# Rest pairs of the first layer as squares made once for all chunks, and another layout of kinds in layer 2

## What was changed

The rest pairs are now the squares of fields 0 to 11. They are multiplied, rounded and subtracted once, for all chunks, in a layout of 96 partitions (12 fields x 8 stretches of two chunks), stored to two DRAM tensors, and read back chunk by chunk into one tile of 76 rows (lo, hi, hi) by three small transfers. The rest has a kind R of its own with no work on VectorE, ScalarE and GpSimd in chunks 1 to 15. The kinds of layer 2 are laid out anew in chunks 1 to 14. The fields of a chunk are seven tiles instead of eight.

```diff
-E, S, D = "E", "S", "D"
-KINDS = ("DSES", "SDESSDSSES", "SSDSSESESS")
-
-KINDS_ODD = ("DSES", "SDSSESSDES", "SDSSESDESS")
-KINDS_LAST = ("SDES", "SDSSSSSDES", "DSESESDSSD")
+E, S, D, R = "E", "S", "D", "R"
+KINDS = ("DSER", "SDESSDSSES", "SDSSDSSEDS")
+
+KINDS_ODD = ("DSER", "SDSSESSDES", "SDSSDSSEDS")
+KINDS_LAST = ("SDER", "SDSSSSSDES", "DSESESDSSD")
 KINDS_FIRST = ("EEEE", "EEEEEEESEE", "EESEESESES")
...
+            def store_rest():
+                sp.wait_ge(rest_hi_ready, 1)
+                sp.dma_start(rest_hi, rest_hi_made.bitcast(fp32)).then_inc(rest_stored, 16)
+                sp.wait_ge(rest_lo_ready, 1)
+                sp.dma_start(rest_lo, rest_lo_made.bitcast(fp32)).then_inc(rest_stored, 16)
+
+            def load_rest(c):
+                if c == 1:
+                    sp.wait_ge(rest_cleared, 1)
+                    sp.wait_ge(rest_stored, 2 * 16)
+                else:
+                    sp.wait_ge(rest_used, c - 1)
+                j, half = divmod(c, 2)
+                for first, part in ((0, rest_lo), (BLOCK, rest_hi), (2 * BLOCK, rest_hi)):
+                    rows = part.rearrange("(f j) t x -> j f (t x)", j=8)[j, :, half * COLS:(half + 1) * COLS]
+                    sp.dma_start(rest_tile[first:first + REST, :].bitcast(fp32), rows).then_inc(rest_loaded, 16)
...
             load_fields(1, 0)
             load_fields(1, 2)
+            store_rest()
             for p in range(QUADS):
                 load_weights(2, p)
+            load_rest(1)
...
-                for q in range(2, QUADS):
+                load_spread(c + 1, 2)
+                if c + 2 < CHUNKS:
+                    load_rest(c + 2)
+                for q in range(3, QUADS):
                     load_spread(c + 1, q)
...
             def multiply(layer, c, couples):
+                couples = [k for k in couples if kinds(layer, c)[k] != R]
...
+            def multiply_rest():
+                dve.wait_ge(rest_fields_loaded, 16)
+                nc.vector.tensor_tensor(rest_raw, rest_fields, rest_fields, ALU.mult).then_inc(rest_raw_ready, 1)
...
             multiply(0, 1, range(EARLY))
+            multiply_rest()
             for c in range(CHUNKS):
...
+            def split_rest_lo():
+                pool.wait_ge(rest_hi_ready, 1)
+                nc.gpsimd.tensor_tensor(rest_lo_made, rest_raw, rest_hi_made.bitcast(fp32),
+                                        ALU.subtract).then_inc(rest_lo_ready, 1)
...
+                    elif what == "rest":
+                        pe.wait_ge(rest_loaded, 3 * 16 * c)
...
+                    if what == "rest":
+                        passes += [(w_hi[0][:, len(SPLIT_TILES[0]) - 1, :], rest_tile, ROWS_REST)]
+                        tiles = 0
...
             spread_maps1(0)
+            act.wait_ge(rest_raw_ready, 1)
+            nc.scalar.activation(rest_hi_made, rest_raw, ACT.Copy).then_inc(rest_hi_ready, 1)
```

More of the change, by code:

```diff
@@ L48, in split_of @@
 def split_of(layer, c, couples=None):
-    return [k for k in (couples or range(COUPLES[layer])) if kinds(layer, c)[k] != E]
+    return [k for k in (couples or range(COUPLES[layer])) if kinds(layer, c)[k] in S + D]
 def tiles_of(layer, wanted):
     return [t for t in range(LAYER_TILES[layer]) if any(kinds(layer, c)[t // 2] in wanted for c in (0, 1, 2, 3, LAST))]
-SPLIT_TILES = [tiles_of(n, S + D) for n in range(3)]
+SPLIT_TILES = [tiles_of(n, S + D + R) for n in range(3)]
 assert SPLIT_TILES[0][:-1] == list(range(len(SPLIT_TILES[0]) - 1)) and SPLIT_TILES[0][-1] == TILES0 - 1
-assert all(k[0][-1] != E for k in (KINDS, KINDS_ODD, KINDS_LAST)) and KINDS_FIRST[0] == E * COUPLES[0]
+assert all(k[0][-1] == R for k in (KINDS, KINDS_ODD, KINDS_LAST)) and KINDS_FIRST[0] == E * COUPLES[0]
 assert all(k[n][-1] != E for k in (KINDS, KINDS_ODD, KINDS_LAST) for n in (1, 2))
@@ L70 @@
 SPREAD_RING = 7
-W0_CUTS = (0, 2, TILES0)
+W0_CUTS = (0, 2, TILES0 - 1)
 W0_PARTS = 2
@@ L90 @@
 assert SUM_DIRECT_AT <= SUM_LAST_AT <= KEPT and MAPS1_AT <= KEPT and FINISH_AT <= MAPS1_AT
-FIELD_CUTS = (0, 3, 5, 1 + TILES0)
+FIELD_CUTS = (0, 3, 5, TILES0)
+REST_ROWS = REST * 8
+REST_RAW = (2, 3)
 def segments():
@@ L120, in schedules @@
             kind = kinds(layer, c)[k]
-            todo.append(("exact" if kind == E else "hi", layer, c, k))
-            if kind != E:
+            todo.append(({E: "exact", R: "rest"}.get(kind, "hi"), layer, c, k))
+            if kind in S + D:
                 pending.append((at + LO_LAGS[layer], layer, c, k))
@@ L204, in pair_places @@
     for field in range(REST):
-        partner = taken[field].pop()
+        partner = taken[field].pop(0)
+        assert partner == field
         for first in range(0, 3 * BLOCK, BLOCK):
@@ L212, in pair_places, with cin_kernel @@
     return left, right, used
-def cin_kernel(nc, x_fields, x_spread, w0, w1, w2, b, out):
+def cin_kernel(nc, x_fields, x_rest, x_spread, w0, w0_rest, w1, w2, b, rest_lo, rest_hi, out):
     fp32 = mybir.dt.float32
@@ L236, in cin_kernel @@
         bias = sb("bias", [128, 3])
-        fields = sb("fields", [128, 1 + TILES0, COLS])
+        fields = sb("fields", [128, TILES0, COLS])
+        rest_tile = sb("rest_tile", [ROWS_REST, COLS], fp32r)
         field_copies = fields[:, 0, :]
@@ L248, in cin_kernel @@
         sums = sb("sums", [128, 2, 2 * STORED * EXAMPLES])
-        w0_staged = raw[:, :, :, :].rearrange("p r t c -> p (r t c)")[:, 0:2 * TILES0 * OUT].rearrange(
+        w0_staged = raw[:, :, :, :].rearrange("p r t c -> p (r t c)")[:, 0:2 * (TILES0 - 1) * OUT].rearrange(
             "p (t h s) -> p t h s", h=2, s=OUT)
+        rest_fields, rest_raw = [raw[0:REST_ROWS, place, :, :] for place in REST_RAW]
+        rest_hi_made = hi[0:REST_ROWS, HI_RING - 1, :, :]
+        rest_lo_made = lo[0:REST_ROWS, LO_RING - 1, :, :]
         z = [pb(f"z{n}", [128, COLS]) for n in range(3)]
@@ L259, in cin_kernel @@
         w0_loaded = [sem(f"w0_loaded{p}") for p in range(W0_PARTS)]
+        w0_rest_loaded = sem("w0_rest_loaded")
+        rest_fields_loaded = sem("rest_fields_loaded")
+        rest_raw_ready = sem("rest_raw_ready")
+        rest_hi_ready = sem("rest_hi_ready")
+        rest_lo_ready = sem("rest_lo_ready")
+        rest_stored = sem("rest_stored")
+        rest_cleared = sem("rest_cleared")
+        rest_loaded = sem("rest_loaded")
+        rest_used = sem("rest_used")
         warm_ready = sem("warm_ready")
@@ L295, in wait_contracted @@
                 engine.wait_ge(exact_used, PLACE[E][layer, c, k] + 1)
+            elif what == "rest":
+                engine.wait_ge(rest_used, c)
             else:
@@ L309, in tiles_in, with wait_rest_made @@
             return min(2, LAYER_TILES[layer] - 2 * k)
[L311 to L316, removed]
+        def wait_rest_made(engine, place, ring):
+            if place == ring - 1:
+                engine.wait_ge(rest_stored, 2 * 16)
         def low_part(layer, c, k):
-            if rest(layer, k):
-                return hi[low_rows(layer, k), PLACE["SD"][layer, c, k] % HI_RING, 0:1, :]
             return lo[:, USED[layer, c, k] % LO_RING, :, :]
@@ L383, in _ @@
             load_fields(0, 2)
+            sp.dma_start(w_exact[0][0:ROWS_REST, TILES0 - 1, :], w0_rest).then_inc(w0_rest_loaded, 16)
+            sp.dma_start(rest_fields, x_rest).then_inc(rest_fields_loaded, 16)
             load_early(0)
@@ L396, in _ @@
                 if c + 2 < CHUNKS:
-                    wait_multiplied(sp, 0, c + 1, COUPLES[0] - 1)
+                    wait_multiplied(sp, 0, c + 1, COUPLES[0] - 2)
                     for p in range(3):
                         load_fields(c + 2, p)
-                for q in range(2, QUADS):
+                load_spread(c + 1, 2)
+                if c + 2 < CHUNKS:
+                    load_rest(c + 2)
+                for q in range(3, QUADS):
                     load_spread(c + 1, q)
@@ L417, in multiply @@
                     if layer == 0:
-                        rows = ROWS_REST if k == COUPLES[0] - 1 else 128
+                        rest = k == COUPLES[0] - 1
+                        rows = REST if rest else 128
                         ahead = c == 1 and k < EARLY
@@ L424, in multiply @@
                         by = early[:, 0, :] if ahead else copies if c else field_copies
-                        by_field = (early if ahead else fields)[0:rows, 1 + 2 * k:1 + 2 * k + tiles, :]
+                        first = 0 if rest else 1 + 2 * k
+                        by_field = (early if ahead else fields)[0:rows, first:first + tiles, :]
                     else:
@@ L439, in multiply @@
                             dve.wait_ge(s_lo_ready, S_LOW[COUPLE[S][count - RAW_RING]] + 1)
+                        elif count == REST_RAW[1]:
+                            dve.wait_ge(rest_lo_ready, 1)
                         products, ready = raw[0:rows, count % RAW_RING, 0:tiles, :], raw_ready
@@ L458, in split_lo @@
                 wait_low_free(dve, count)
```

(62 more changed lines are left out.)

## The computation

```python
x0 = inputs
xk = inputs
...
for idx, (W, b) in enumerate(params):
    z = jnp.einsum('bhd,bkd,hks->bsd', x0, xk, W) + b[None, :, None]
    z = jax.nn.relu(z)
    if idx != n_layers - 1:
        half = z.shape[1] // 2
        xk = z[:, :half, :]
        direct.append(z[:, half:, :])
    else:
        direct.append(z)
logit = jnp.sum(jnp.concatenate(direct, axis=1), axis=-1)
```

## The kernel as it stood

| | before |
|---|---|
| time, median of 3 | 559.42 us |
| span of the profiled execution | 558.3 us |
| TensorE busy | 550.0 us (99%) |
| VectorE busy | 528.2 us (95%) |
| GpSimd busy | 518.9 us (93%) |
| ScalarE busy | 381.6 us (68%) |
| VectorE busy from 100 to 205 us | 105.0 us |
| VectorE busy from 345 to 450 us | 103.2 us |
| start of the sum of direct maps, chunks 1, 6, 8, 10, 12, 14, 15 | 79.30, 244.54, 311.29, 378.35, 445.42, 513.01, 544.07 us |
| start of the VectorE operation that follows the 76x512 product of 268.35 us | 268.95 us |
| longest wait of VectorE after 60 us | 3.62 us, for the maps of layer 1, chunk 15 |
| TensorE's granted clock from 100 us on | 1.00 |

### Its profile

One profiled execution on the slowest core, in us unless ns is written; L12 is line 12 of the kernel. 1 busy time (PEld: TensorE's weight loads), 2 busy tenths in 40 slices (PEclk: granted clock), 3 DMA queues, 4 the chain that ended last, 5 costly groups with the idle time before them and its releaser, 6 DMA issues.

```text
span 558.3 us, 6212 instructions
## 1 busy us (share of the span) xinstructions
PE 550.0 (99%) x2012; PEld 378.3 (68%) x2012; DVE 528.2 (95%) x490; ACT 381.6 (68%) x429; POOL 518.9 (93%) x236
## 2 busy tenths in 40 slices
PE   7999999999999999999999999999999999999997
PEld 3346667777777767777777777767677777777765
DVE  4679999999999999999999999999999999999976
ACT  0447685877768687685777777677776867767654
POOL 0349999999999999999999999999999999999995
PEclk8999999999999999999999999999999999999999
DMA  8997382754838276491836738175492836736000
GB/s 329 416 411 320 124 336 74 287 235 172 355 89 328 110 279 258 150 373 63 340 130 214 313 148 340 58 281 238 156 371 73 301 154 234 303 127 225 26 2 9
DMA packets 21633, 122.18 MB, mean 219 GB/s; under 512 B 2528, under 2 KB 3552, under 8 KB 11360
## 3 DMA queue, kind: packets, MB, share of 16 engines
q1 hardware_dynamic: 21312, 121.51, 57.1%
q10 hardware_dynamic: 288, 0.26, 0.2%
HBM read 121.24 MB, written 0.52 MB: 218 GB/s over the span
## 4 chain that ended last, share of the span: by engine, by line
PE 91%; POOL 3%; issue 2%; DVE 1%; ACT 1%; DMA 1%; ACTq 0%
PE z L632 91%; POOL lo L536 3%; DMA raw<-w 1%; DVE exact L445 1%; ACT maps L696 0%; POOL w_lo L552 0%; ACT L696 0%; DVE raw L445 0%; ACT hi L677 0%; ACT final L717 0%; DVE sums L474 0%; DVE w_exact L497 0%; ACTq L295 0%
## 5 line engine op out<-in xcount | busy, mean ns | idle before, releaser
L536 POOL TENSOR_TENSOR lo<-raw,hi 128x1024 fp32r<-128x1024 f32 x206 | 487.7, 2398 | 9.4 <-ACT hi L677 7.7
L677 ACT ACTIVATE hi<-raw 128x1024 fp32r<-128x1024 f32 (+1 forms) x221 | 225.6, 1030 | 121.6 <-DVE raw L445 112.2
L445 DVE TENSOR_TENSOR raw<-spread,maps 128x1024 f32<-128x1024 f32 x192 | 228.3, 1209 | 3.0 <-POOL lo L536 1.5
L632 PE MATMUL z<-hi,w_hi 128*128 128x512 f32 (+1 forms) x563 | 227.7, 409 | 0.0
L632 PE MATMUL z<-hi,w_lo 128*128 128x512 f32 x517 | 203.9, 394 | 0.0
L632 PE MATMUL z<-lo,w_hi 128*128 128x512 f32 x548 | 192.0, 440 | 0.2 <-POOL lo L536 0.2
L632 PE MATMUL z<-exact,w_exact 128*128 128x512 f32 (+1 forms) x378 | 178.0, 598 | 3.2 <-DVE exact L445 2.4
L632 PEld LDWEIGHTS z<-lo,w_hi 128*128 128x128 f32 x548 | 102.5, 188 | 50.6 <-issue 28.7
L632 PEld LDWEIGHTS z<-hi,w_hi 128*128 128x128 f32 (+1 forms) x563 | 105.7, 188 | 32.4 <-issue 7.2
L632 PEld LDWEIGHTS z<-exact,w_exact 128*128 128x128 f32 (+1 forms) x378 | 71.4, 190 | 65.9 <-issue 53.4
L632 PEld LDWEIGHTS z<-hi,w_lo 128*128 128x128 f32 x517 | 97.0, 188 | 23.8 <-issue 0.7
(11 more groups left out here) (21 smaller groups left out, 74.1 us busy)
## 6 DMA issues: line engine op xcount, KB each, us to landing
spread<-x_spread SPq DMA_DIRECT2D x80, 1024.0 KB, 8.2
fields<-x_fields SPq DMA_DIRECT2D x31, 768.0 KB, 6.8
fields<-x_fields SPq DMA_DIRECT2D x15, 512.0 KB, 5.5
w_exact<-w SPq DMA_DIRECT2D x10, 256.0 KB, 14.5
spread<-x_fields SPq DMA_DIRECT2D x1, 768.0 KB, 10.1
raw<-w SPq DMA_DIRECT2D x1, 640.0 KB, 6.7
spread<-x_fields SPq DMA_DIRECT2D x1, 512.0 KB, 10.8
out<-sums SPq DMA_DIRECT2D x8, 64.0 KB, 7.6
```

The costliest lines, as they stand in the source:

```text
L445: nc.vector.tensor_tensor(products, by_field, by[0:rows, :].unsqueeze(1).to_broadcast([rows, tiles, COLS]), ALU.mult).then_inc(ready, 1)
L536: nc.gpsimd.tensor_tensor(low_part(layer, c, k), raw[low_rows(layer, k), PLACE[S][layer, c, k] % RAW_RING, 0:tiles_in(layer, k), :], hi[lo ...
L632: mm = nc.tensor.matmul(z_of(layer, c)[:, :], w[0:rows, :], part[0:rows, :], start=(step == FIRST_STEP[layer, c] and p == 0), stop=(step = ...
L677: nc.scalar.activation(hi[0:rows, count % HI_RING, 0:tiles, :], products, ACT.Copy).then_inc(hi_ready, 1)
```

## Timing with the edit

Slower: a run takes 3.6% more time than it did.

| | before | after |
|---|---|---|
| time, median | 559.38 us | 579.65 us (579.04 to 579.80) |
| ratio to before | | 1.0356, 95% interval 1.0345 to 1.0368 |
| span of the profiled execution | 558.3 us | 577.7 us |
| TensorE busy | 550.0 us | 556.6 us (96%) |
| VectorE busy | 528.2 us | 549.3 us (95%) |

A forecast was written before the change was run, and what follows sets the result against it. VectorE was to replace TensorE as the bound at 34.0 us a chunk: 8.1 us more, plus 2.5 us of waits, less some 3 to 4 us in chunk 15, about 6.5 us more: 566 us, between 562 and 570 us.

The forecast's parts named there:

- TensorE would no longer be the bound: Chunks 1 to 14: one exact layer-2 couple becomes split, so TensorE needs 0.62 us less for two chunks, 66.4 us.
- VectorE's bare count, 34.0 us a chunk, 8.1 us more over 13 chunks: Chunks after 1 through 14: three added D subtractions, two rest products fewer per two chunks; 441.8 us instead of 433.7 us.
- Waits of D subtractions, 0.2 us a chunk, 2.5 us in all: VectorE: D subtractions following their product by one operation may wait for ScalarE, estimated 0.2 us a chunk, 2.5 us in all.
- The squares made once would fall into idle time of chunk 0, at no price: Chunk 0: making the squares once falls into idle time; no time was added for it.
- Chunk 15 would give back 3 to 4 us: Chunk 15: VectorE's 3.6 us wait for maps absorbs the added subtraction and shrinks with TensorE's backlog; 3 to 4 us back.
- The way to the other side: TensorE's passes alone set the end, saving 14 x 0.31 us, 555 us; chance of faster by over 0.2%: 0.09.

## Afterwards

### Why the forecast had the right direction and too small a size

The forecast was 566 us, between 562 and 570; 579.65 us were measured. The main cause is the one it named. The new kinds of layer 2 give VectorE three more subtractions in two chunks, each 1.13 us, against two rest products of 0.60 us less, and VectorE replaces TensorE as the engine that sets the pace: 34.63 us a chunk after the change, against 33.36 us on average before (13 chunks in 433.7 us). With one of the three D subtractions of layer 2 given to GpSimd instead, the kernel took 562.74 us, so this one subtraction a chunk, with the waits that it brings, carries 16.9 of the 20.3 us. With the old kinds and only the squares made once it took 561.59 us; with the new kinds and the old rest product 583.05 us.

Point by point, in microseconds of the profiled executions, where the forecast's sum of 6.6 us (8.1 + 2.5 - 4, thus with the upper end of what it expected back in the last chunk; rounded there to 6.5) stands against 19.4 us:

- **TensorE would no longer be the bound.** Right. Its work for two chunks was put at 66.4 us, and with one D less on VectorE, where TensorE had long stretches without a gap, two chunks took 66.4 us; VectorE and GpSimd were close to full there too.
- **VectorE's bare count, 34.0 us a chunk, 8.1 us more over 13 chunks.** Right as a count from chunk 1 on: 29 operations of 1.13 us and two sums of 0.60 us are 33.97 us. With the rest products gone and the old kinds of layer 2, two early chunks took 64.9 us, where 65.8 - 1.2 = 64.6 us was reckoned.
- **Waits of D subtractions, 0.2 us a chunk, 2.5 us in all.** This step failed. A chunk took 34.63 us, 0.66 us over the count, and 13 of them 449.9 us instead of 433.7 us, thus 16.2 us more against a forecast of 10.6 us. The forecast looked only at a subtraction that follows its product too closely and so waits for ScalarE; such a wait measures 0.05 us and occurs twice a chunk, 0.1 us. The larger part lies on the other side: a subtraction directly before the next D product, which needs the single d_raw buffer back, makes the pitch 1.25 to 1.35 us instead of 1.13 us, and one product waits 0.17 us for the maps. With the same kinds in an order that has fewer such neighbours a chunk took 34.31 us and the kernel 575.68 us.
- **The squares made once would fall into idle time of chunk 0, at no price.** This price was put at nothing, and the count of added operations began only at chunk 1; both failed. The multiplication did fall into idle time, and the sum of chunk 0 came no later (45.63 us after 45.80 us), but the sum of chunk 1 came at 82.40 us instead of 79.30 us, 3.1 us later. With the new kinds of layer 2 alone it came at 80.63 us, 1.3 us later: chunk 1 already has a D subtraction more (1.1 us), which the forecast left out. With the squares made once and the old kinds it came at 80.73 us, 1.4 us later, although a rest product of 0.6 us is gone. The remaining 0.3 us arise only where both are together. In the kernel with the whole change VectorE waits 1.2 us there for a late load of spread fields, and a correction of the weights takes 1.5 us instead of 0.6 us; with the squares and the old kinds that load was awaited 0.2 us and the correction took 2.3 us. Why the correction becomes longer no run shows. VectorE in the kernel before, then with the squares made once and the old kinds:

```profile
61.08 0.61 DVE L482 TENSOR_TENSOR w_hi<-w_exact,w_hi 64x128 fp32r<-64x128 f32 x1 [1.03 <-ACT w_hi L686]
```

```profile
61.29 2.27 DVE L530 TENSOR_TENSOR w_hi<-w_exact,w_hi 64x128 fp32r<-64x128 f32 x1 [1.03 <-ACT w_hi L753]
...
80.73 0.68 DVE L515 TENSOR_REDUCE sums<-direct 128x32 f32<-128x512 f32 x1
```

With the squares made once and the old kinds the whole kernel is 2.1 us slower than before, although it does less work. How this price is divided between the transfers, the late loads and the correction could not be separated: with the spread loads moved ahead of the squares' tile TensorE waited 5.3 us for the tile and the time rose to 566.61 us.

- **Chunk 15 would give back 3 to 4 us.** This step failed. The distance from the sum of chunk 14 to that of chunk 15 is 31.18 us, where it was 31.06 us before the change. The wait for the maps only shrank from 3.62 to 2.46 us, just what the added subtraction takes. A smaller backlog of TensorE brought nothing: in chunk 15 layer 1 has seven S couples, GpSimd works them back to back after the change as before, and after the change TensorE waits for it (0.69 and 0.47 us); the maps are ready 10.5 us after the start of layer 1's last product, against 10.6 us before. The timeline of GpSimd in that stretch after the change:

```profile
534.37 23.65 POOL L592 TENSOR_TENSOR lo<-raw,hi 128x1024 fp32r<-128x1024 f32 x10 [1.53 <-ACT hi L744]
```

- **The way to the other side: VectorE's work hides in its waits, 555 us.** It did not happen. VectorE's wait-free stretches left no room for the added work, and even with the squares made once and the old kinds, where TensorE had no gaps from 100 us on, the kernel took 561.59 us.

The waits, the stretch up to chunk 1 and chunk 15 make up 5.6, 3.1 and about 4 us, together the 12.8 us that were missed.

The Trainium skill, "VectorE: DVE Perf Modes", section "The TRN2 errata", gives (N + 151) / 0.96 ns for an fp32 tensor_tensor add of N elements a partition. An estimate by it is 1.22 us for 1024. The trace agrees for the length of a record (1.21 to 1.22 us), while the price in a full queue is the pitch of 1.13 us.

### What to carry to other kernels

When two or three engines are full at the same time, count each one's operations for a whole period by their start-to-start distance; an exchange that relieves the present bound by 0.3 us a chunk and loads the next by more than its slack makes the kernel slower. Add the neighbours to the count: an operation that reuses the only buffer of the one directly before it costs more than the pitch, and another order of the same work can win it back. The chain of waits can name a follower: it put 57% on GpSimd here, and giving GpSimd one subtraction more and VectorE one less made the kernel 16.9 us faster. So test a suspected engine by giving it more work before relieving it.

### What the runs showed of the hardware

Two VectorE operations of 128x1024 fp32 that do not depend on each other start 1.13 us apart although each record is 1.21 to 1.22 us long, an overlap of 0.08 us. Where the second has to wait until the first has finished, the distance was 1.25 us within layer 2 and 1.35 us at the border to layer 0; no run shows where the 0.10 us between these two come from. The Trainium skill, "VectorE: DVE Perf Modes", section "The DRAIN you can't avoid", says that a semaphore between chained operations costs nothing extra, measured there on copies. Here an operation that waited for the one directly before it started 0.12 to 0.22 us later than one that did not, and the measurement decides.

From 14 to 56 us the kernel after the change moved 389 to 416 GB/s in stretches of 14 us, with its DMA engines busy all the time. The Trainium skill, "DMA: Bandwidth & Descriptors", section "Specifications", gives 435 GB/s as the ceiling of the fabric; the traces stay a little below it. A tile that comes in three transfers of only 24 KB, issued behind two of 1024 KB, was awaited 5.3 us by TensorE, against 0.44 us when issued ahead of them.

In the kernel with the squares made once, the old kinds and the spread loads moved ahead, TensorE stood still from 39.7 us until the tile landed at 45.0 us. The busy time by stretch shows that the granted clock fell from 1.00 to 0.50, the lower of its two levels (1.2 GHz instead of 2.4 GHz), while TensorE waited, and was back at 1.00 from 50 us on:

```profile
40.00:42.00 2.00, 0.00 (x0) 0.00 (x0) 2.00 (x3) 1.22 (x3) 1.20 (x1) 1.00 1.01 422
42.00:44.00 2.00, 0.00 (x0) 0.00 (x0) 2.00 (x2) 1.09 (x2) 1.30 (x2) 0.65 1.03 331
44.00:48.00 4.00, 2.99 (x4) 1.50 (x5) 0.01 (x1) 2.47 (x4) 3.57 (x2) 0.50 1.03 407
50.00:52.00 2.00, 2.00 (x8) 1.26 (x7) 2.00 (x3) 0.36 (x1) 0.00 (x0) 1.00 1.04 326
```

The eight exact matmuls behind the tile show the price, first with the loads in the order of the change (clock 1.00), then with the loads moved:

```profile
39.88 3.67 PE L699 MATMUL z<-exact,w_exact 128*128 128x512 f32 x8
43.19 0.60 PE L699 MATMUL z<-hi,w_hi 128*128 128x512 f32 x1
```

```profile
45.60 5.50 PE L701 MATMUL z<-exact,w_exact 128*128 128x512 f32 x8
50.53 0.80 PE L701 MATMUL z<-hi,w_hi 128*128 128x512 f32 x1
```

From their start to the next matmul they took 4.93 us instead of 3.31 us, 1.6 us more. The sum of direct maps of chunk 0 came at 51.52 us instead of 45.35 us, 6.2 us later, for 4.9 us of added wait. The time of the whole kernel rose by 5.0 us only, as the next chunk took 2.6 us less.
